# Criss-cross attention: whole fp32 queries and keys, a projection of halves alone, and a ring of eight

## The edit

The projection takes all 16 tiles as halves. GpSimd makes the low part of six of them and VectorE of ten (before: four and four). Queries and keys are evicted once each, in fp32, on 64 partitions: the queries by ScalarE, the keys by VectorE, straight from PSUM; their low parts and the key copies through DMA go. A similarity tile is one fp32 matmul of 128 columns over 64 partitions in place of two fp32r matmuls of 256 columns over 128, and takes a quarter of a bank; four banks hold four groups in place of two. The ring holds eight pairs. The output stores are put in another order, since keys and turned queries now lie on chunks 0 and 1 alone.

```diff
-    RING = 7
+    RING = 8
@@
-                ("x", 3), ("col", 6)] + [("col", n) for n in range(RING, HALF // 2)] + \
+                ("x", 3), ("col", 6), ("col", 7)] + [("col", n) for n in range(RING, HALF // 2)] + \
@@
-    STORES = [(0, 0), (1, 0), (2, 0), (2, 1), (2, 2), (2, 3), (0, 1), (1, 1), ("x", 7)] + \
-        [(0, 2), (1, 2), (0, 3), (1, 3)] + [(3, q) for q in range(4)]
-    POOL_QK = (0, 4, 8, 12)
+    STORES = [(0, 0), (1, 0), (1, 1), (1, 2), (1, 3), (0, 1), ("x", 7), (0, 2), (0, 3)] + \
+        [(c, q) for c in (2, 3) for q in range(4)]
+    POOL_QK = (0, 2, 5, 8, 11, 14)
@@ projection, TensorE
                 for s in range(SPLITS):
                     if s % 2 == 0 and s >= 4:
-                        pe.wait_ge(qk_lo, b * UNITS + s // 2 - 1)
+                        pe.wait_ge(q_made, b * UNITS + s // 2 - 1)
+                        pe.wait_ge(k_made, b * UNITS + s // 2 - 1)
+                    split_ready(b, s)
-                    if is_split(s):
-                        split_ready(b, s)
-                        hi, lo = slot("hi", s), slot("lo", s)
-                        last = products(dst, [(wqk_hi[:, c], wqk_lo[:, c], hi[:, :, c], lo[:, :, c]) for c in range(CH)])
-                    else:
-                        pe.wait_ge(x_loaded[s // 2], b * 32 + 32)
-                        for c in range(CH):
-                            chunk = ap(xs[m][:, c, 2 * s, :], [(W, 2), (HALF * W, 2), (1, W)])
-                            last = pe.matmul(dst, wqk_whole[:, c], chunk, start=(c == 0), stop=(c == CH - 1))
+                    hi, lo = slot("hi", s), slot("lo", s)
+                    products(dst, [(wqk_hi[:, c], wqk_lo[:, c], hi[:, :, c], lo[:, :, c])
+                                   for c in range(CH)]).then_inc(qk_mm, 1)
@@ similarities, TensorE
-                    if n >= 2:
-                        pe.wait_ge(s_out, b * 2 * GROUPS + n - 1)
+                    if n >= S_BANKS:
+                        pe.wait_ge(s_out, b * 2 * GROUPS + n - S_BANKS + 1)
-                        pe.matmul(dst, queries, keys[0], start=True, stop=False)
-                        last = pe.matmul(dst, queries, keys[1], start=False, stop=True)
+                        if n < GROUPS:
+                            last = pe.matmul(dst, queries[:, P * t:P * t + P], keys[m][:, P * t:P * t + P],
+                                             start=True, stop=True)
+                        else:
+                            last = pe.matmul(dst, q_cols[m][:, t], col_keys(t, keys[m]), start=True, stop=True)
@@ evictions, ScalarE
-                    act.activation(by_parity(q_parts[0:64], i),
-                                   ap(ps[0:64, QK_BANK + i % 2, 0:1], [(W, 2 * ROWS), (1, 2), (2, HALF)]),
-                                   ACT.Identity, bias=bqk_sb[0:64, :])
-                    act.activation(unit_pixels(k_high[m][64:128], i), ps[64:128, QK_BANK + i % 2, :],
-                                   ACT.Identity, bias=bqk_sb[64:128, :]).then_inc(qk_hi, 1)
-                    if i:
-                        copy_k(i - 1)
+                    act.activation(by_parity(queries, i),
+                                   ap(ps[0:CQ, QK_BANK + i % 2, 0:1], [(W, 2 * ROWS), (1, 2), (2, HALF)]),
+                                   ACT.Identity, bias=bqk_sb[0:CQ, :]).then_inc(q_made, 1)
@@ evictions, VectorE
-                    dve.wait_ge(qk_hi, b * UNITS + i + 1)
-                    for e in range(2):
-                        dve.scalar_tensor_tensor(
-                            out=by_parity(q_parts[64:128], i)[:, :, e, :],
...
-                    last = dve.scalar_tensor_tensor(
-                        out=unit_pixels(k_low[m][64:128], i), in0=ps[64:128, QK_BANK + i % 2, :],
...
-                    last.then_inc(qk_lo, 1)
+                    dve.wait_ge(qk_mm, b * SPLITS + 2 * i + 2)
+                    dve.tensor_scalar(unit_pixels(keys[m], i), ps[CQ:2 * CQ, QK_BANK + i % 2, :], bqk_sb[CQ:2 * CQ, :],
+                                      None, ALU.add).then_inc(k_made, 1)
```

More of the change, by code:

```diff
@@ L93, in criss_cross @@
         wqk_lo = sb("wqk_lo", [P, CH, P], F32R)
-        wqk_whole = sb("wqk_whole", [P, CH, P], F32)
         split_lo = sb("split_lo", [P, 2, 2, CH, P], F32R)
@@ L136, in criss_cross @@
         pt_whole, split_hi = shared(("pt_whole", [P, 2, SET, 64], F32), ("split_hi", [P, 2, 2, CH, P], F32R))
-        pt_first, q_parts, v_ring = shared(("pt_first", [P, 2, SET, 64], F32), ("q_parts", [P, PIX], F32R),
+        pt_first, queries, v_ring = shared(("pt_first", [P, 2, SET, 64], F32), ("queries", [CQ, PIX], F32),
                                            ("v_ring", [P, RING, 2, CH, 2 * P], F16))
@@ L142, in criss_cross @@
         more_lo, s_col = shared(("more_lo", [P, 2, 2, CH, P], F32R), ("s_col", [P, HALF, 64], F32))
-        with nc.sbuf_tensor("before_weights", [P, CH * PIX - 2 * CH * C], F32), \
+        with nc.sbuf_tensor("before_weights", [P, CH * PIX - 2 * CH * C - CH * P], F32), \
+                nc.sbuf_tensor("wqk_sb", [P, CH, P], F32) as wqk_sb, \
                 nc.sbuf_tensor("wv_t_sb", [P, CH, C], F32) as wv_t_sb, \
@@ L151, in criss_cross @@
             pass
-        xs, v_rows, k_high, k_low, q_cols = [None] * 2, [None] * 2, [None] * 2, [None] * 2, [None] * 2
+        xs, v_rows, keys, q_cols = [None] * 2, [None] * 2, [None] * 2, [None] * 2
         for region in (1, 0):
             m = 1 - region
-            with nc.sbuf_tensor(f"k_high{m}", [P, PIX], F32R) as k_high[m], \
-                    nc.sbuf_tensor(f"k_low{m}", [P, PIX], F32R) as k_low[m], \
-                    nc.sbuf_tensor(f"q_cols{m}", [P, HALF, P], F32R) as q_cols[m]:
+            with nc.sbuf_tensor(f"keys{m}", [CQ, PIX], F32) as keys[m], \
+                    nc.sbuf_tensor(f"q_cols{m}", [CQ, HALF, P], F32) as q_cols[m]:
                 pass
@@ L170, in criss_cross @@
         S_BANK, V_BANK, QK_BANK, PT_BANK = 0, 4, 6, 4
-        V_BANKS = 4
+        V_BANKS, S_BANKS = 4, 4
         OUT_BANKS = (0, 1, 2, 3, 6, 7)
@@ L184, in criss_cross @@
         x_loaded = [sem(f"x_loaded{i}") for i in range(UNITS)]
-        stored = [[sem(f"stored{c}{q}") for q in range(4)] for c in range(2)] + \
-            [[sem(f"stored{c}")] * 4 for c in range(2, CH)]
+        stored = [[sem(f"stored0{q}") for q in range(4)]] + [[sem(f"stored{c}")] * 4 for c in range(1, CH)]
         hi_split = sem("hi_split")
@@ L192, in criss_cross @@
         qk_mm = sem("qk_mm")
-        qk_hi = sem("qk_hi")
-        qk_lo = sem("qk_lo")
-        k_copied = [sem(f"k_copied{i}") for i in range(UNITS)]
+        q_made = sem("q_made")
+        k_made = sem("k_made")
         q_turned = sem("q_turned")
@@ L256, in col_keys @@
         def col_keys(t, part):
-            return ap(part[:, 2 * t:2 * t + 1], [(W, H), (1, 4)])
+            return ap(part[:, 2 * t:2 * t + 1], [(W, H), (1, 2)])
         def unit_pairs(t, b, m, i):
@@ L295, in placed_whole @@
             return whole(g)[64 * a:64 * a + 64].rearrange("p (i k) (j e) -> p i k j e", k=2, e=2)[:, :, k]
-        def is_split(s):
-            return s >= SPLITS or s % 2 == 0
         def by_pool(s):
[L303 to L313, removed]
+            return s >= SPLITS or s in POOL_QK
+        DVE_SPLITS = sum(not by_pool(s) for s in range(ALL_SPLITS))
         def wait_lo_split(eng, b, s):
@@ L317, in wait_lo_split @@
                 n = sum(by_pool(r) for r in range(s + 1))
-                eng.wait_ge(lo_split_pool, b * POOL_SPLITS + n)
+                eng.wait_ge(lo_split_pool, b * (ALL_SPLITS - DVE_SPLITS) + n)
             else:
-                n = sum(by_vector(r) for r in range(s + 1))
+                n = sum(not by_pool(r) for r in range(s + 1))
                 eng.wait_ge(lo_split, b * DVE_SPLITS + n)
         def split_low(eng, b, m, s):
-            wait_hi_split(eng, b, s)
+            eng.wait_ge(hi_split, b * ALL_SPLITS + s + 1)
             if s < SPLITS:
@@ L353, in load @@
                     sp.dma_start(dst, src).then_inc(x_loaded[i], 16)
-            sp.dma_start(wqk_whole[:], wqk_t.rearrange("(c p) n -> p c n", p=P)).then_inc(w_loaded, 16)
+            sp.dma_start(wqk_sb[:], wqk_t.rearrange("(c p) n -> p c n", p=P)).then_inc(w_loaded, 16)
             sp.dma_start(bqk_sb[:], bqk).then_inc(w_loaded, 16)
@@ L415, in _ @@
             image(B - 1, 1, False)
-            for c, q in [(c, q) for c in range(2) for q in range(4)]:
-                sp.wait_ge(stored[c][q], 16 * B + 16)
-            for c in range(2, CH):
+            for q in range(4):
+                sp.wait_ge(stored[0][q], 16 * B + 16)
+            for c in range(1, CH):
                 sp.wait_ge(stored[c][0], 64 * B + 16)
@@ L436, in split_ready @@
             def split_ready(b, s):
-                wait_hi_split(pe, b, s)
+                pe.wait_ge(hi_split, b * ALL_SPLITS + s + 1)
                 wait_lo_split(pe, b, s)
@@ L448, in v_tiles @@
                     elif t >= V_BANKS - 2:
```

(112 more changed lines are left out.)

## What the kernel has to compute

```python
q = jnp.einsum('bchw,oc->bohw', x, Wq) + bq[None, :, None, None]
k = jnp.einsum('bchw,oc->bohw', x, Wk) + bk[None, :, None, None]
v = jnp.einsum('bchw,oc->bohw', x, Wv) + bv[None, :, None, None]
e_h = jnp.einsum('bchw,bcgw->bhwg', q, k)      # along a column
e_h = jnp.where(diag, NEG_INF, e_h)
e_w = jnp.einsum('bchw,bchu->bhwu', q, k)      # along a row
att = jax.nn.softmax(jnp.concatenate([e_h, e_w], axis=3), axis=3)
out_h = jnp.einsum('bcgw,bhwg->bchw', v, att[..., :h])
out_w = jnp.einsum('bchu,bhwu->bchw', v, att[..., h:])
return gamma[0] * (out_h + out_w) + x
```

## Baseline

| | us |
|---|---|
| median of three runs | 3094.53 |
| lowest and highest | 3093.71, 3098.98 |
| the profiled execution's own time | 3104.73 |
| its span in the profile | 3102.8 |
| TensorE busy | 2919.2 (94%) |
| VectorE busy | 2142.2 (69%) |
| ScalarE busy | 1827.3 (59%) |
| GpSimd busy | 1201.5 (39%) |

### One profiled run, no edit

How to read it: one execution, slowest core, us unless ns; L and a number is a source line. 1 busy time by engine, 2 the same in 40 slices (tenths; PEclk the granted TensorE clock), 3 DMA queues, 4 the chain that set the end, 5 groups by cost and what they waited for, 6 DMA issues and landing times.

```text
span 3102.8 us, 66640 instructions
## 1 busy us (share of the span) xinstructions
PE 2919.2 (94%) x23552; PEld 2550.3 (82%) x23552; DVE 2142.2 (69%) x2585; ACT 1827.3 (59%) x3219; POOL 1201.5 (39%) x839
## 2 busy tenths in 40 slices
PE   6999999999899999989989999999989999999996
PEld 5888888888788888888878888888888888888886
DVE  4767676786667867668666786766867677686765
ACT  4646657465474655746556475564655656566573
POOL 3334434333343333443334333344333443343442
PEclk9999999999999999999999999999999999999998
DMA  5384574936649366493754937549374493845746
GB/s 166 84 284 136 162 261 96 329 93 204 207 98 336 86 218 204 94 346 70 232 180 94 347 74 228 192 105 338 71 250 164 108 336 75 269 154 152 277 92 235
DMA packets 526666, 577.60 MB, mean 186 GB/s; under 512 B 49632, under 2 KB 443360, under 8 KB 526304
## 3 DMA queue, kind: packets, MB, share of 16 engines
q1 hardware_dynamic: 505824, 539.41, 55.1%
q10 hardware_dynamic: 20480, 33.57, 4.1%
HBM read 270.80 MB, written 268.44 MB: 174 GB/s over the span
## 4 chain that ended last, share of the span: by engine, by line
PE 66%; SPq 8%; DVE 6%; issue 6%; DMA 6%; ACT 4%; ACTq 2%; POOL 1%; DVEq 0%; POOLq 0%
PE ps L431 16%; PE ps L432 16%; PE ps L433 15%; DMA v_ring<-v_dram 5%; PE ps L468 4%; PE ps L491 4%; PE ps L492 3%; SPq L369 3%; SPq L353 3%; PE ps L541 3%; PE ps L543 2%; PE ps L542 2%; SPq L393 2%; ACTq L570 2%; DVE q_parts L701 1%
## 5 line engine op out<-in xcount | busy, mean ns | idle before, releaser
L329 POOL TENSOR_TENSOR split_lo<-xs,split_hi 128x1024 fp32r<-128x1024 f32 x304 | 742.4, 2442 | 1293.7 <-ACT split_hi L563 1284.2
L431 PE MATMUL ps<-wv_hi,split_hi 128*128 128x512 f32 x2048 | 817.7, 399 | 3.1 <-DVE v_rows L750 2.4
L432 PE MATMUL ps<-wv_lo,split_hi 128*128 128x512 f32 x2048 | 814.0, 397 | 0.0
L433 PE MATMUL ps<-wv_hi,split_lo 128*128 128x512 f32 x2048 | 806.5, 394 | 0.0
L750 DVE SCALAR_TENSOR_TENSOR v_rows<-ps,v_mul,v_rows 128x512 f16<-128x512 f32 x512 | 368.8, 745 | 471.9 <-ACT v_rows L624 467.9
L624 ACT ACTIVATE v_rows<-ps,v_mul 128x512 f16<-128x512 f32 x512 | 344.2, 682 | 404.0 <-PE ps L433 355.9
L563 ACT ACTIVATE split_hi<-xs 128x1024 fp32r<-128x1024 f32 x304 | 319.8, 1052 | 297.2 <-PE ps L433 200.9
L431 PEld LDWEIGHTS ps<-wv_hi,split_hi 128*128 128x128 f32 x2048 | 386.6, 189 | 98.9 <-DVE v_rows L750 5.7
L433 PEld LDWEIGHTS ps<-wv_hi,split_lo 128*128 128x128 f32 x2048 | 384.0, 187 | 97.7
L432 PEld LDWEIGHTS ps<-wv_lo,split_hi 128*128 128x128 f32 x2048 | 386.3, 189 | 83.7
L883 POOL TENSOR_TENSOR pt<-pt_whole,pt 64x512 f16<-64x512 f32 x192 | 221.9, 1156 | 477.8 <-ACT pt_whole L615 472.2
(11 more groups left out here) (94 smaller groups left out, 5433.5 us busy)
## 6 DMA issues: line engine op xcount, KB each, us to landing
xs<-x_dram SPq DMA_DIRECT2D x256, 512.0 KB, 8.6
v_dram<-v_rows SPq DMA_DIRECT2D x2048, 64.0 KB, 2.1
v_ring<-v_dram SPq DMA_DIRECT2D x256, 512.0 KB, 9.1
out_dram<-xs SPq DMA_DIRECT2D x256, 512.0 KB, 7.4
k_high<-k_high ACTq DMA_DIRECT2D x128, 128.0 KB, 4.8
k_low<-k_low ACTq DMA_DIRECT2D x128, 128.0 KB, 4.7
wv_t_sb<-wv_t_dram SPq DMA_DIRECT2D x1, 1024.0 KB, 6.2
wv_sb<-wv_dram SPq DMA_DIRECT2D x1, 1024.0 KB, 9.9
```

Source lines behind the costliest of these rows:

```text
L329: eng.tensor_tensor(by_row(slot("lo", s)), x_tiles(m, rows_of(s)), by_row(slot("hi", s)).bitcast(F32), ALU.subtract).then_inc(lo_split_poo ...
L431: pe.matmul(dst, lh, rh, start=(c == 0), stop=False)
L432: pe.matmul(dst, lh, rl, start=False, stop=False)
L433: last = pe.matmul(dst, ll, rh, start=False, stop=(c == CH - 1))
```

## Measured

The kernel now needs 1.5% less time.

| | before | after |
|---|---|---|
| median, us | 3094.12 (4 runs) | 3047.39 (4 runs) |
| lowest and highest, us | 3089.59, 3098.98 | 3043.79, 3050.59 |
| ratio of after to before | | 0.9848, 95% interval 0.9829 to 0.9867 |
| the profiled execution's own time, us | 3104.73 | 3043.79 |
| its span, us | 3102.8 | 3041.9 |

The kernel is 1.5% faster, 46.7 us by the medians, 2.9 us for each of the 16 images. VectorE, which lost two of its three evictions, is busy for longer, and so is GpSimd.

What follows compares the result with a forecast made beforehand. TensorE, 94% busy, was taken as the bound. Per image 5 (projection) + 2 (maxima chain) + 0.5 (eighth pair), less about 1 us, gave 6.5 us, for 16 images 104 us: 2990 us, range 2955 to 3045.

Steps and rivals of the forecast that it cites:

- The step that failed: Projection of each image: 28 us of matmuls and 2 to 3 us idle, some 5 us less.
- the chain of maxima: VectorE's maxima and small steps from projection to value tile 4: starts some 2 us sooner, through one 0.8 us key eviction.
- an eighth pair: Apply stage, loaded by DMA (0.91 busy): an eighth pair in the ring may save 0.5 us for each image.
- 2.7 us less for each image: Projection matmuls: eight whole tiles of 1.74 us become tiles of halves of 1.4 us, 8 x 0.34 us.
- Less about 1 us for ScalarE's and GpSimd's extra splits arriving late: Deduction from each image's summed gain, about 1 us, for added splits of ScalarE and GpSimd that come late.
- the forecast 28 us of matmuls and 2 to 3 us idle: Projection of each image after the change: TensorE's estimated matmul time and idle time, some 5 us less together.
- The shorter evictions and the key copies gone: Projection's eviction chain: drops one ScalarE eviction, VectorE's low parts of queries and keys, and key copies; about 4.7 us idle before.
- The similarities, 128 passes of 0.11 us as before: Similarity stage: still 128 instructions, each 128-column whole fp32 pass half of 1.74 / 8 us, so no change.
- The way to the other side: Similarities: a 128-column fp32 pass costs 0.22 us like 256, 28 us for 15, kernel near 3200 us; slower given 0.06.

## Looking back

### Why the prediction was wrong

The forecast was 2990 us, 104 us less; measured were 3047 us, 47 us less. The direction was right, the size was not.

The main cause: taking all projection tiles as halves gives VectorE ten subtractions of two SBUF operands for each image in place of four, and GpSimd six in place of four, and these two engines hold each other up. In the kernel after, VectorE's subtraction takes 1.91 us on the mean and up to 3.65 us, where it takes 1.22 us alone. With its second operand moved to PSUM (a kernel that leaves the true low part out), all of them took 1.22 us, the projection fell from 35.2 to 30.4 us, and the kernel took 2975 us (0.9578 of before, in place of 0.9848). With VectorE's subtraction left as it was and GpSimd's subtractions cut to 32 elements in place of 1024, the kernel took 2973 us (0.9573).

The step that failed is the projection: it was to become 5 us shorter by shorter matmuls and a shorter eviction chain, less about 1 us for splits that come late, and it became 0.5 us shorter. The rest of the sum came out near its forecast: 2.6 us for the 2 us of the chain of maxima, though in part by luck, and an eighth pair that stays open.

- "2.7 us less for each image" by the shorter tiles: the matmuls did shrink by that. But the splits that this takes cost more. With the projection half whole again and the rest of the change kept, the projection took 31.3 us, not 35.3, and the kernel 2990 us, not 3068 us (both with seven pairs in the ring). So this part of the change, forecast as a gain, cost 4.9 us for each image.
- "Less about 1 us for ScalarE's and GpSimd's extra splits arriving late": this is the term that was mis-sized, and it leaves out VectorE's own six further subtractions. Without the hold the projection took 30.4 us, within the forecast 28 us of matmuls and 2 to 3 us idle; the hold added 4.8 us, and it came through VectorE. By its own durations alone VectorE had no more to do than before. A unit's evictions went from 1.70 to 0.76 us, so an image's evictions and subtractions came to 8 x 1.70 + 4 x 1.27 = 18.7 us before and would have come to 8 x 0.76 + 10 x 1.22 = 18.3 us after. With the hold they came to 8 x 0.76 + 10 x 1.91 = 25.2 us. The trace of before had the hold in small: VectorE's subtractions had a mean of 1.27 us and a longest of 1.67 us for a shortest of 1.21 us, in a stage with four of them. The estimate took each engine by itself.
- The shorter evictions and the key copies gone: right. With the whole queries and keys and the old projection, the projection took 31.3 us on the mean in place of 35.7, and TensorE never stood still in the one looked at, where before it was idle for some 4.7 us.
- The chain of maxima "starts some 2 us sooner": right, 1.0 us behind the projection in place of 3.1 us. From the last projection matmul to value tile 4 an image takes 21.5 us in place of 24.1. But that this was worth the forecast 2 us is in part luck. Before, the chain already ended 0.3 us before TensorE came to value tile 4, so a chain that starts sooner gains only what TensorE gains on its own way there.
- The similarities, 128 passes of 0.11 us as before, "so no change": wrong, though a whole pass of 128 columns did take 0.11 us. The passes of before were longer than assumed, 0.120 us on rows and 0.145 us on columns, 17.0 us in all, and TensorE stood still for another 1.5 us. The stage shrank by 3.8 us, and 1.2 us of it came back as a wait for VectorE's chain. With passes that took as long after as before, the sooner chain could have brought these 1.5 us at most, an estimate from these rows. The two errors, the chain's worth and the similarities' length, made up for each other in the sum. Neither gain comes alone: with contiguous keys in the kernel before, the similarities shrank by 1.2 us, 0.9 us of it came back as a wait, and the kernel did not get faster (1.0023).
- "The eighth pair may save 0.5 us": not decided. With seven pairs the ratio was 0.9877 (0.9849 to 0.9905), with eight 0.9848 (0.9829 to 0.9867).
- The way to the other side, a whole pass of 128 columns as dear as one of 256: it didn't happen, 0.112 us against 0.217 us.

By chance the kernel with the whole queries and keys but the old projection took the 2990 us that were forecast for all of the change.

### What to carry to other kernels

When work is added to VectorE and GpSimd at once, don't add up each engine's own time. Look in the trace for a spread in the durations of one and the same operation. As the dear end of the range, cost each VectorE operation with two SBUF operands as if GpSimd's operation ran before it (3.65 us here, with a mean of 1.91 us, for 1.22 us alone). Where the work must be done, let one operand come from PSUM if it can, or leave the work with TensorE: a whole fp32 tile of 1.74 us was cheaper here than a 1.4 us tile of halves whose low part came late. And before a stage is made shorter, see which other engine's chain ends right behind it.

### What the runs showed of the hardware

- VectorE's subtraction of two SBUF operands next to GpSimd's: 1.22 us alone, 3.65 us when GpSimd's 2.38 us operation came between. It began, by the record, at 1162.87 us, while a turn of GpSimd's ran until 1163.11 us, and was passed over once more: GpSimd's next operation, begun at 1163.06 us, was served first. The Trainium skill, page "SBUF — State Buffer", section "Who interferes with whom", says that a VectorE instruction with two SBUF inputs contends with a GpSimd instruction that reads SBUF. The same page's section "Summary: rules for kernel authors" says that the second one to issue blocks until the first has finished. The traces agree with the block, 3.65 us for 2.38 + 1.22. By the records it was not always the one with the earlier start that went first: of the 42 subtractions above 2.5 us, 28 waited out a GpSimd subtraction whose record starts later than their own. When each was issued the records don't tell, and GpSimd's are rough.
- The hold goes both ways: GpSimd's turn of the queries took 1.02 us on the mean after the change, 0.66 us when VectorE read its second operand from PSUM. VectorE's evictions from PSUM (0.76 us) and its maxima over SBUF (2.28 us, one operand) showed no spread beside GpSimd.
- An fp32r pass of 256 columns whose moving operand lies in runs of four elements, 64 apart, took 0.145 us, and 0.119 us with contiguous columns. A whole fp32 pass over 128 columns in runs of two took as long as a contiguous one, 0.112 us.
